# Cross attention with keys on the score rows, whole fp32 probabilities, and each pass's boundary filled with the next pass's queries

## What was changed

Scores are computed with one tile of 128 keys on the partitions and four heads' queries (512 columns) along the bank, three fp32r products of 512 columns, in two banks used in turn. One pass handles four heads, so each layer has 8 passes of 17 or 16 tiles, 264 tiles in all. ScalarE copies each score tile to memory (KEEP) and VectorE folds it into a running maximum (MAX). At the pass's end TensorE turns the maxima (TURN), VectorE reduces and negates them (NEG), and a product with a matrix of ones spreads them over a bank (ROW). In the next pass VectorE adds that to each kept tile (SUB), ScalarE takes the exponential in place (EXP), GpSimd adds the tile to running sums (SUM), and TensorE multiplies it, whole in fp32, by the values, also whole (PV), 512 columns into one of two output banks. Transposes and splits of probabilities and the low part of the values are gone. Denominators come as four products of one column each (COLS), their inverses are spread by another product with ones (SPREAD). Queries are computed as columns directly, 128 columns per product, and those of the pass after next are laid between TURN, ROW and SPREAD. The weight ring has 8 slots instead of 5.

```diff
-RING = 5
-LAG = 2
+RING = 8
+GROUPS = 8
+SLOTS = 17
+SCORE_BANKS = 2
+OUT_BANKS, MAX_BANK, WORK_BANKS = (2, 3), 4, (5, 6, 7)
+DELAY = 2
...
+    def boundary(g, h, leftover):
+        more, old = h + 1 < GROUPS, g >= 0
+        o = [("QA", h + 1)] if more else []
+        o += ([("HOLD", g)] if old else []) + leftover
+        o += [("TURN", h), ("NEG", h)]
+        o += [("QB", h + 1)] if more else []
+        o += [("COLS", g), ("INV", g)] if old else []
+        o += [("ROW", h), ("SUB", h, 0)]
+        o += [("QC", h + 1), ("QCOL", h + 1)] if more else []
+        o += [("SPREAD", g), ("OUT", g)] if old else []
+        return o
...
+        for i in range(tiles + DELAY):
+            k = i - DELAY
+            scored = ahead and 0 <= k < tiles
...
+            if scored:
+                plan += [("S", h, k)]
+            if i < tiles:
+                plan += [("EXP", g, i)]
+            if scored:
+                plan += [("KEEP", h, k)]
+            if i + 1 < tiles:
+                plan += [("SUB", g, i + 1)]
+            if scored:
+                plan += [("MAX", h, k)]
+            if 1 <= i <= tiles:
+                plan += [("SUM", g, i - 1), ("PV", g, i - 1)]
...
     # TensorE
+                        for h in {"QA": (0, 1), "QB": (2,), "QC": (3,)}[kind]:
+                            for c in range(DC):
+                                mm = pe.matmul(dst[:, h * P:(h + 1) * P], w[c][:, h * P:(h + 1) * P], xlnT[:, c, :],
+                                               start=(c == 0), stop=(c == 3))
...
                     elif kind == "S":
-                        three_passes(pe, banks[:, c, 0:self.cuts[c]],
-                                     [(q_hi[:, h, :], q_lo[:, h, :], k_hi[:, k], k_lo[:, k])]
+                        dst = bank_for(u % SCORE_BANKS, "s_max", t.at("s_max") + 1)
...
+                        three_passes(pe, dst, [(k_hi[:, k], k_lo[:, k], q_hi[:], q_lo[:])]
                                      ).then_inc(self.sem("s_full"), 1)
...
                     elif kind == "PV":
-                            v = (v_hi[:, tile, kv * P:(kv + 1) * P], v_lo[:, tile, kv * P:(kv + 1) * P])
-                            mm = three_passes(pe, dst, [(*v, pt_hi[:, buf, m], pt_lo[:, buf, m])],
-                                              start=(tile == 0), stop=(tile == self.tiles - 1))
+                        pe.wait_ge(self.sem("exps"), self.before.get("exps", 0) + u + 1)
...
+                        pe.matmul(banks[:, OUT_BANKS[g % 2], :], values[:, tile, kv * P:(kv + 1) * P],
+                                  scores[:, u % SLOTS, :], start=(tile == 0), stop=(tile == self.tiles - 1)
+                                  ).then_inc(self.sem("pv"), 1)
...
     # ScalarE
+                    elif kind == "KEEP":
+                        u = self.unit(e)
+                        act.wait_ge(self.sem("s_full"), t.at("s_full"))
+                        if u >= SLOTS:
+                            act.wait_ge(self.sem("pv"), self.before.get("pv", 0) + u - SLOTS + 1)
+                            act.wait_ge(self.sem("sums"), self.before.get("sums", 0) + u - SLOTS + 1)
+                        nc.scalar.activation(scores[:, u % SLOTS, :], banks[:, u % SCORE_BANKS, :],
+                                             ACT.Copy).then_inc(self.sem("s_kept"), 1)
                     elif kind == "EXP":
+                        s = scores[:, self.unit(e) % SLOTS, :]
+                        act.wait_ge(self.sem("subs"), self.before.get("subs", 0) + self.unit(e) + 1)
+                        nc.scalar.activation(s, s, ACT.Exp).then_inc(self.sem("exps"), 1)
...
     # VectorE
+                    elif kind == "SUB":
+                        nc.vector.tensor_tensor(s, s, banks[:, MAX_BANK, :], ALU.add).then_inc(self.sem("subs"), 1)
...
                     elif kind == "MAX":
+                        dve.wait_ge(self.sem("s_kept"), self.before.get("s_kept", 0) + u + 1)
...
+                            ins = nc.vector.tensor_tensor(top[:], top[:], s, ALU.max)
...
     # GpSimd
+            def pool(self, pool):
+                def visit(e, t):
+                    if e[0] == "SUM":
+                        pool.wait_ge(self.sem("exps"), self.before.get("exps", 0) + u + 1)
...
+                            ins = nc.gpsimd.tensor_tensor(total[:], total[:], s, ALU.add)
```

More of the change, by code:

```diff
@@ L76, in part @@
     return bass.ds(start, size)
-RING = 5
-LAG = 2
[L87 to L199, removed]
-        return o
[L203 to L207, removed]
@@ new lines, with attention_plan, keys, values @@
+RING = 8
[4 more added lines that the diff above has]
+DELAY = 2
+def attention_plan(layer, tiles, per_kv, per_pair):
+    chunks, value_steps = (tiles + 3) // 4, (tiles + 1) // 2
+    def keys(c):
+        return [("K", c)], [("KOUT", c)]
+    def values(k, g):
+        return [("V", k)], [("VOUT", k, g)]
+    def both(pair):
+        return pair[0] + pair[1]
+    def first_scores(c):
+        units = [(0, k) for k in range(4 * c, min(4 * c + 4, tiles))]
+        return [e for u in units for e in (("S", *u), ("KEEP", *u), ("MAX", *u))]
+    def first_queries():
+        return [("QA", 0), ("QB", 0), ("QC", 0), ("QCOL", 0), ("QHI", 0), ("QLO", 0)]
+    def boundary(g, h, leftover):
[8 more added lines that the diff above has]
+        o += [("SPREAD", g), ("OUT", g)] if old else []
+        return o
+    plan, early_values = [], 0
+    if layer == 0:
+        plan += [("WK",), ("CTX", 0), ("WV",), ("CTX", 1)]
+        for c in range(4):
+            plan += both(keys(c)) + both(values(2 * c, -1)) + both(values(2 * c + 1, -1))
+            plan += [("CTX", c + 1)] if 1 <= c < 3 else []
+            plan += first_queries() if c == 0 else []
+            plan += first_scores(c)
+        plan += both(keys(4)) + both(values(8, -1)) + first_scores(4)
+        early_values = 9
+    else:
+        plan += [("WK",), ("WV",)] + both(keys(0)) + both(keys(1)) + both(values(0, -1)) + first_queries()
+        for c in range(4):
+            plan += first_scores(c)
+            plan += both(keys(c + 2)) if c < 2 else [("WK",)] if c == 2 else []
+            plan += both(values(c + 1, -1))
+        early_values = 5
+    plan += boundary(-1, 0, [])
+    for g in range(GROUPS):
+        h = g + 1
+        ahead = h < GROUPS
+        new_keys = ahead and h % per_kv == 0
+        new_values = ahead and h % per_pair == 0
+        next_values = list(range(value_steps)) if new_values else []
+        first_values = list(range(early_values, value_steps)) if g == 0 else []
+        for i in range(tiles + DELAY):
+            k = i - DELAY
+            scored = ahead and 0 <= k < tiles
+            evictions = []
+            if i == 1 and ahead:
+                plan += [("QHI", h), ("QLO", h)]
+            if i == 2 and new_values:
+                plan += [("WV",)]
+            if new_keys and i % 4 == 0 and i // 4 < chunks:
+                fill, out = keys(i // 4)
+                plan += fill
+                evictions += out
+            if first_values and i % 2 == 0 and first_values[0] <= i // 2 + 2:
+                fill, out = values(first_values.pop(0), -1)
+                plan += fill
+                evictions += out
+            if next_values and i >= 3 and i % 2 == 1:
+                fill, out = values(next_values.pop(0), g)
+                plan += fill
+                evictions += out
+            if g and i == 2:
+                plan += [("WO", g - 1, 2), ("WO", g - 1, 3), ("XADD",)]
+            if i == 14 and h + 1 < GROUPS and (h + 1) % per_kv == 0:
+                plan += [("WK",)]
+            if scored:
[10 more added lines that the diff above has]
+                plan += [("SUM", g, i - 1), ("PV", g, i - 1)]
+            if g and i == 1:
+                plan += [("WOA", g - 1, 0), ("WO", g - 1, 1)]
+            plan += evictions
+        if ahead:
+            plan += boundary(g, h, [e for k in next_values for e in both(values(k, g))])
+        else:
+            plan += [("HOLD", g), ("COLS", g), ("INV", g), ("SPREAD", g), ("OUT", g)]
+            plan += [("WOA", g, 0)] + [("WO", g, j) for j in (1, 2, 3)] + [("XADD",)]
+    return plan
@@ L214 @@
     "WV": {"wv_hi": 2, "wv_lo": 2},
[L215 to L219, removed]
-    "S": {"s_full": 1},
-    "MAX": {"max_step": 1},
-    "NEG": {"neg_max": 1},
+    "QA": {"work": 1, "q_part": 1},
+    "QB": {"q_part": 1},
+    "QC": {"q_part": 1},
+    "QCOL": {"q_col": 1},
+    "QHI": {"q_hi": 1},
+    "QLO": {"q_lo": 1},
+    "K": {"work": 1, "k_full": 1},
+    "KOUT": {"k_hi": 1, "k_lo": 1},
+    "V": {"work": 1, "v_full": 1},
+    "VOUT": {"v_out": 1},
+    "S": {"s_full": 1},
+    "KEEP": {"s_kept": 1},
+    "MAX": {"s_max": 1},
+    "TURN": {"work": 1, "m_turned": 1},
+    "NEG": {"m_neg": 1, "m_diag": 1},
+    "ROW": {"m_row": 1},
+    "SUB": {"subs": 1},
     "EXP": {"exps": 1},
-    "T": {"t_full": 1, "p_hi": 1, "p_lo": 1},
+    "SUM": {"sums": 1},
     "PV": {"pv": 1},
```

(174 more changed lines are left out.)

369 lines of the change are left out of this document (139 added, 230 removed).

## The program it belongs to

```python
hidden = concat([context, latents])          # layer 0; context alone in layer 1
q = latents @ Wq; k = hidden @ Wk; v = hidden @ Wv
scores = einsum('bqhgd,bkhd->bhgqk', q, k) * scale
attn = softmax(scores.astype(float32), axis=-1)
out = einsum('bhgqk,bkhd->bqhgd', attn, v)
return out.reshape(b, q_len, 32 * 128) @ Wo
```

## Baseline

| what | value |
|---|---|
| median of 3 runs | 1343.52 us (1342.74 to 1346.37) |
| the profiled execution | 1342.59 us, span 1340.8 us, granted clock 0.982 |
| busy over the span | PE 1258.1 us (94%), PEld 1042.7, DVE 733.5, ACT 667.9, POOL 130.1 |
| chain that ended last | PE 83%, DVE 7%, ACT 5%, issue 3%, DMA 1% |
| score products, L479, L480, L481 (x288 each) | 116.1, 107.9 and 107.9 us busy |
| 30 to 430 us, inside layer 0's cross attention, PE busy | 388.6 of 400 us, POOL 1.6 us |
| 650 to 1050 us, inside layer 1's, PE busy | 391.9 of 400 us, POOL none |
| 430 to 620 us, what lies between them, PE busy | 169.6 of 190 us |
| 1100 to 1340 us, mainly the state-space block, PE busy | 219.3 of 240 us |

### Its profile

How to read it: one execution, slowest core, us unless ns; L and a number is a source line. 1 busy time by engine, 2 the same in 40 slices (tenths; PEclk the granted TensorE clock), 3 DMA queues, 4 the chain that set the end, 5 groups by cost and what they waited for, 6 DMA issues and landing times.

```text
span 1340.8 us, 20172 instructions
## 1 busy us (share of the span) xinstructions
PE 1258.1 (94%) x7600; PEld 1042.7 (78%) x7600; DVE 733.5 (55%) x1568; ACT 667.9 (50%) x1617; POOL 130.1 (10%) x114
## 2 busy tenths in 40 slices
PE   6999999999999897899999999999999877999996
PEld 4988888978978665588889788888978677778772
DVE  5465565446556254235644464456445467778782
ACT  4355454346546244225544453345345447778771
POOL 0000000000002000000000000000000004565560
PEclk9999999999999999999999999999999979999997
DMA  7011111031031546021010310111025266888820
GB/s 238 1 33 40 55 41 56 1 95 40 1 95 62 182 134 215 14 63 40 9 48 1 103 55 1 60 43 56 1 64 191 101 202 242 300 297 294 304 77 9
DMA packets 73772, 129.41 MB, mean 97 GB/s; under 512 B 6712, under 2 KB 19771, under 8 KB 73420
## 3 DMA queue, kind: packets, MB, share of 16 engines
q1 hardware_dynamic: 73676, 128.11, 28.9%
HBM read 127.77 MB, written 0.33 MB: 96 GB/s over the span
## 4 chain that ended last, share of the span: by engine, by line
PE 83%; DVE 7%; ACT 5%; issue 3%; DMA 1%; SPq 0%; POOL 0%; POOLq 0%; DVEq 0%; ACTq 0%
PE banks L479 15%; PE banks L480 14%; PE banks L481 14%; PE banks L690 8%; PE banks L1462 4%; PE banks L637 4%; PE banks L722 4%; PE banks L1522 3%; ACT prob L786 2%; PE banks L985 2%; PE banks L1502 2%; PE banks L1487 1%; PE banks L1488 1%; PE banks L715 1%; PE banks L1492 1%
## 5 line engine op out<-in xcount | busy, mean ns | idle before, releaser
L807 DVE TENSOR_TENSOR pt_lo<-banks,pt_hi 128x512 fp32r<-128x512 f32 (+1 forms) x272 | 182.4, 671 | 159.9 <-ACT pt_hi L794 159.8
L794 ACT ACTIVATE pt_hi<-banks 128x512 fp32r<-128x512 f32 (+1 forms) x272 | 159.6, 587 | 159.7 <-PE banks L690 158.0
L786 ACT ACTIVATE prob<-banks,stat 128x448 f32<-128x448 f32 (+1 forms) x288 | 185.4, 653 | 13.0 <-DVE stat L874 13.0
L868 DVE TENSOR_REDUCE stat<-banks 128x1 f32<-128x448 f32 (+1 forms) x288 | 175.7, 639 | 11.9 <-PE banks L481 11.8
L690 PE MATMUL banks<-const,prob 128*128 128x128 f32 x1056 | 160.8, 274 | 20.5 <-ACT prob L786 16.9
L479 PE MATMUL banks<-pt_hi,v_hi 128*128 128x256 f32 x528 | 174.1, 330 | 2.6 <-DVE heads L902 2.6
L690 PEld LDWEIGHTS banks<-const,prob 128*128 128x128 f32 x1056 | 128.2, 141 | 51.1 <-issue 26.2
L480 PE MATMUL banks<-pt_lo,v_hi 128*128 128x256 f32 x528 | 148.8, 282 | 0.0
L481 PE MATMUL banks<-pt_hi,v_lo 128*128 128x256 f32 x528 | 148.8, 282 | 0.0
L479 PE MATMUL banks<-k_hi,q_hi 128*128 128x448 f32 (+1 forms) x288 | 116.1, 403 | 2.5 <-ACT prob L786 2.5
L479 PE MATMUL banks<-wv_hi,ctx_hi 128*128 128x256 f32 x392 | 111.1, 283 | 2.2 <-DVE wv_lo L807 1.7
(11 more groups left out here) (268 smaller groups left out, 2356.1 us busy)
## 6 DMA issues: line engine op xcount, KB each, us to landing
s_w<-s_in SPq DMA_DIRECT2D x36, 1024.0 KB, 5.5
ring<-Wq SPq DMA_DIRECT2D x64, 256.0 KB, 3.4
ring<-Wo SPq DMA_DIRECT2D x64, 256.0 KB, 3.0
s_w<-s_out SPq DMA_DIRECT2D x16, 1024.0 KB, 5.5
m_wo<-m_wo SPq DMA_DIRECT2D x32, 256.0 KB, 3.0
s_acum<-acum_rows SPq DMA_DIRECT2D x16, 512.0 KB, 6.1
e_w<-e_w SPq DMA_DIRECT2D x6, 1024.0 KB, 9.6
prob<-ctxT SPq DMA_DIRECT2D x4, 896.0 KB, 10.1
```

The source lines that it names most:

```text
L786: nc.scalar.activation(prob[:, slot, o:o + w], banks[:, c, 0:w], ACT.Exp, bias=stat[:, slot, 10:11], accum_out=stat[:, slot, c:c + 1]).the ...
L794: nc.scalar.activation(pt_hi[:, n % 3, 0:w], bank[:, 0:w], ACT.Copy).then_inc(self.sem("p_hi"), 1)
L807: return nc.vector.tensor_tensor(out, in0, hi.bitcast(F32), ALU.subtract)
L868: nc.vector.tensor_reduce(stat[:, slot, 5 + c:6 + c], banks[:, c, 0:self.cuts[c]], AX.X, ALU.max).then_inc(self.sem("max_step"), 1)
```

## Measured

Run time went down by 1.2%.

The kernel after takes 1327.7 us (median of 4 runs, 1326.89 to 1329.85) beside 1343.13 us for the kernel before: ratio 0.9883, 95% interval 0.9863 to 0.9903. That is 15 us faster, where 333 us were forecast. The profiled execution has a span of 1325.1 us and a granted clock of 0.965 (before 0.982).

The account below looks back on a forecast made before the run. TensorE was taken as the limit in both cross attentions: 1343.5 us, less 386 us of its work, plus 48 us of boundary idle, gave 1006 us. Predicted 1010 us, range 975 to 1085.

Parts of the forecast that it names:

- That TensorE is the limit, and that VectorE, ScalarE and GpSimd stay below it in the step: Both cross attentions: TensorE busy 389 of 400 and 392 of 400 us; other engines' operations all below its 2.15 us step.
- the step was put at 2.15 us: Step per tile on TensorE in the kernel after: 1.26 us of scores and 0.89 us of values.
- Removed: ... 160.8 us, and ... 471.7 us; added ... 236: TensorE, cross attentions: probability transposes and three value products leave, 264 whole fp32 products come; its work falls about 386 us.
- the row reading: Rows' busy times add up; whole value products alone in the kernel before: 156 us faster, about 1187 us.
- the 161 us: TensorE's row time for all transposes of probabilities, 160.8 us, counted as removed in full.
- 20 us above the old spreading, less 10 for the query transposes: TensorE: spreading maxima and denominators, turning maxima and one-column sums add about 20 us; dropped query transposes return about 10.
- The idle boundaries: At 16 boundaries a chain of some 6 us, mostly covered by query products, idles TensorE 3 us each, 48 us.
- Memory contention between GpSimd and VectorE: Rival inside "faster" (0.96): they take turns at memory, a step costs 2.9 us, 0.75 us more, 264 times; about 1200 us.
- The way to slower: Two score banks and in-place exponentials chain the step, 4.7 us against 3.65 before; 1620 us; chance of slower 0.03.

## Afterwards

### Why the prediction was wrong

**That TensorE is the limit, and that VectorE, ScalarE and GpSimd stay below it in the step, was right.** Tile operations of 0.68, 0.63 and 1.30 us fit into the step. But the margin was overrated: the step was put at 2.15 us, from rows that overlap, and is 1.56 us, beside 1.37 us for VectorE's two operations and 1.30 to 1.40 us for GpSimd's sum; and at the end of each layer, where no scores are left, GpSimd was the limit. With every whole value product replaced by three fp32r products of the same width, the kernel after became 34 us faster, which it could not do if another engine paced it.

**The step that failed was "Removed: ... 160.8 us, and ... 471.7 us; added ... 236": the busy times of TensorE's rows were taken as costs that add up.** The prediction took the transposes' and value products' row times off, added that of the whole fp32 products, and so had TensorE's work fall by 386 us. Products overlap. An fp32r product of 256 columns lasts 0.28 us but the next starts 0.12 us later. At that spacing the 1584 value products cost about 190 us, not 472, and the 264 whole fp32 products that replaced them 0.86 us each, 227 us. That this swap costs time was shown in the kernel before: the whole products alone, without the rest of the change, took it from 1343.9 to 1374.3 us, 30 us slower, where the row reading gives 156 us faster. From the other side, the kernel after with three fp32r products in place of each whole one, in 1293.7 us, was 34 us faster. This is the main cause of the outcome: the part of the change that looked like a gain of 236 us is a loss of some 30. The Trainium skill, in "TensorE: Matmul & The Clock Gate", section "Part 2: What happens when you issue a matmul", says that the drain of one product overlaps the filling of the next, so that back-to-back products are spaced by their columns; the trace agrees, with 0.28 us long products 0.12 us apart. In "FP8 and Floating Point Precision", section "TensorE Precision Notes", it gives a true fp32 product four passes; the trace has 0.86 us against 0.23 us for one fp32r product of 512 columns, 3.8 times. Three split passes against four whole ones are no saving.

**The transposes do pay, but less than half of the 161 us.** With 512 of 1056 left out the kernel before was 36.4 us faster, so about 75 us for all, by scaling. Taking all of them away may be worth more: with half gone the transposes' pieces in the chain fell by about 55 us (8% to 4%), while waits on VectorE, ScalarE and issue grew by about 47 us (15% to 19%), and in the kernel after the copies and splits behind these waits are gone as well. That was not run.

**The new boundary products were taken as 20 us above the old spreading, less 10 for the query transposes; that was about right in sum.** With the spreading products and one-column sums issued twice the kernel after was 38 us slower; the old spreading products hold some 14 us of the chain before (L715, 1% of the span), which leaves 24. Turning the maxima, the rest of that term, takes 64 transposes (L684), and 64 is the number of query transposes that are gone (L643 before): these two cancel, and the 10 us given back for the latter were a row's time again.

**The idle boundaries were put at 3 us for each of 16, 48 us; the loss is smaller and sits elsewhere, in the two last passes.** In the two cross attentions TensorE is idle for 65 us where it was idle for 46, 19 us more. The two waits for GpSimd's last sum are 14.3 us, and two waits in the first pass, for VectorE's maximum at 49.8 and 67.0 us, are 4.03 us each; in the rest it is idle a little less than before. At a boundary inside a layer it need not wait: from 119.97 to 126.59 us the chain is products alone, in pieces that follow each other without a gap. In a layer's last pass no scores are left to interleave, and GpSimd's sums (1.40 us a tile) end after the value products (0.88 us). Cutting every second one of these sums to 8 columns took 17 us off.

**The sum by what was measured:** 75 us of transposes come off; 30 for the whole values, 24 for the spreads and sums, and 17 for the tails come back: 4 us faster. The kernel is 15 us faster. The 11 us left over were not traced to one part; the price by scaling may be too low for the transposes, whose waits went with them. The prediction also had no term for TensorE's clock, and it works the other way. In the two cross attentions the granted clock is 0.97 and 0.97 where it was 1.00 and 0.99, about 23 us of full clock at most (an estimate: 0.03 x 448.5 + 0.03 x 499.3 - 0.01 x 508.0). It stands at 0.50, for example, from 434 to 446 us, behind the wait of 7.4 us. Part of this is in the 17 us of the tails; how much of the rest reaches the end no run shows, so what is left to explain may be more than 11 us.

**The rivals.** Memory contention between GpSimd and VectorE did not show in the step: GpSimd's sum takes 1.30 us with both VectorE operations beside it, against 1.5 us forecast, and 1.40 us from start to start when back to back, also in the last pass. The way to slower, a step whose stages run one behind the other, did not occur; but the forecast had no rival in which the whole product costs more than the split ones, and that one was the case.

### What to carry to other kernels

Cost a product on a busy TensorE by the distance from its start to the next start, or by its piece in the chain of waits, never by its row's duration. A quick test: if the rows of one engine add up to more than its busy time (here 2076 us against 1258), they overlap and cannot be subtracted from the span. Before trading three fp32r passes for one whole fp32 product, set both distances side by side (0.68 against 0.86 us for 512 columns), and look at the last pass, where the work that hid a slower engine is missing. A kernel whose limit is one engine almost everywhere can still lose time where that engine waits, and more behind the wait if its clock falls.

### What the runs showed of the hardware

Transposes of 128 columns start about 0.09 to 0.12 us apart and were worth 0.071 us each when half were left out, though their row says 0.152 us busy and 274 ns each. Products of one column are not free: eight records (four fp32 products) hold the chain for 0.79 us, nearly as long as a whole product of 512 columns. With the value products cut to one fp32r pass, TensorE's 166 us came through as 79, which shows how near VectorE and GpSimd were to the next limit in a kernel whose page has them at 54% and 35%; a lower granted clock, 0.946 for 0.965, is part of it. After TensorE had waited 7.4 us the granted clock was 0.50 for 12 us, and the four one-column products, 0.79 us in the chain elsewhere, took 1.87 us.
